# Layer-0 mixtures: the gate travels with the sorted rows, and the gathers add into the residual in place

**Profile.** How to read it: one execution, slowest core, us unless ns; L and a number is a source line. 1 busy time by engine, 2 the same in 40 slices (tenths; PEclk the granted TensorE clock), 3 DMA queues, 4 the chain that set the end, 5 groups by cost and what they waited for, 6 DMA issues and landing times. The chain is left out here.

```text
span 1289.6 us, 22014 instructions
## 1 busy us (share of the span) xinstructions
PE 898.3 (70%) x5920; PEld 751.4 (58%) x5921; DVE 672.5 (52%) x2407; ACT 485.3 (38%) x989; POOL 549.0 (43%) x543
## 2 busy tenths in 40 slices
PE   4038704866116917999889466899996879998891
PEld 3026603656105716689779454676674757897891
DVE  6763235876673346414334352487786753243442
ACT  4004304645102413535334224454541663443350
POOL 1027072100007163537776510676672007377754
PEclk9559957987657967999999767899996999999996
DMA  5914320000003310113222400000000002132227
GB/s 191 413 47 129 84 53 9 1 1 1 1 2 104 109 52 25 47 40 86 78 76 80 128 23 1 1 1 1 0 1 27 40 1 65 47 84 74 81 65 205
DMA packets 84889, 79.81 MB, mean 62 GB/s; under 512 B 12912, under 2 KB 76144, under 8 KB 83536
## 3 DMA queue, kind: packets, MB, share of 16 engines
q1 hardware_dynamic: 71504, 50.09, 13.7%
q0 software_dynamic: 13312, 28.86, 6.8%
HBM read 42.26 MB, written 36.64 MB: 61 GB/s over the span
## 5 line engine op out<-in xcount | busy, mean ns | idle before, releaser
L1053 POOL DMA_INDIRECT token_y<-b_y,b_goes_to x142 | 138.8, 977 | 94.4 <-ACT b_y L718 62.7
L627 PE MATMUL bank<-b_bxT,b_bw 128*128 128x128 f32 x1136 | 154.8, 279 | 24.7 <-DVE b_bxT L888 24.6
L627 PEld LDWEIGHTS bank<-b_bxT,b_bw 128*128 128x128 f32 x1136 | 137.8, 192 | 33.7 <-DVE b_bxT L888 33.5
L636 PE MATMUL bank<-w2B,b_hT 128*128 x1136 | 150.7, 276 | 0.0
L1047 POOL DMA_INDIRECT sorted_a<-xn,a_pos x64 | 62.7, 980 | 197.0 <-DVE a_pos L846 178.2
L1047 POOL DMA_INDIRECT sorted_b<-xn,b_pos x128 | 125.9, 984 | 38.8 <-issue 36.6
L636 PEld LDWEIGHTS bank<-w2B,b_hT 128*128 128x128 f32 x1136 | 138.0, 192 | 0.6
L711 ACT ACTIVATE b_hT<-bank 128x512 f32<-128x512 f32 x142 | 84.8, 597 | 113.3 <-PE bank L627 107.2
L888 DVE COPY b_bxT<-bank 128x128 f32<-128x128 f32 x142 | 40.8, 287 | 139.1 <-PE bank L620 139.0
L1069 POOL DMA_INDIRECT a_got<-slot_y,a_pos x64 | 61.3, 957 | 81.6 <-DMA slot_y<-a_y 62.7
L718 ACT ACTIVATE b_y<-bank,b_gate_in 128x128 f32<-128x128 f32 x142 | 52.1, 367 | 58.8 <-PE bank L636 58.4
(11 more groups left out here) (451 smaller groups left out, 2032.5 us busy)
## 6 DMA issues: line engine op xcount, KB each, us to landing
b_rows_in<-sorted_b SPq DMA_DIRECT2D x142, 65.0 KB, 1.9
b_got<-token_y SPq DMA_DIRECT2D x32, 256.0 KB, 5.3
a_rows_in<-sorted_a SPq DMA_DIRECT2D x78, 64.0 KB, 1.9
slot_y<-a_y SPq DMA_DIRECT2D x78, 64.0 KB, 1.6
sorted_b<-xnT SPq DMA_DIRECT2D x4, 1170.0 KB, 22.9
w1B<-in_b_w SPq DMA_DIRECT2D x2, 2048.0 KB, 13.6
sorted_a<-xnT POOLq DMA_DIRECT2D x4, 640.0 KB, 12.0
wconv<-in_m_conv SPq DMA_DIRECT2D x1, 2304.0 KB, 9.7
```

The source lines that it names most:

```text
L627: last = pe.matmul(bank[2 + q][:, c * P:(c + 1) * P], bw1[k % DEEP][:, c * P:(c + 1) * P], bxT[q][:], start=True, stop=True)
L636: last = pe.matmul(bank[6 + q][:, 0:D], hT[q][:, c * P:(c + 1) * P], w2[:, bass.ds(e, 1), c, :], start=(c == 0), stop=(c == NC - 1))
L1053: pool.indirect_dma_start(token_y, bass.IndirectOffsetOnAxis(ap=goes_to[j % GROUP][:], axis=0), y[j % GROUP][:], None) \
```

**Starting point.**

| | us |
|---|---|
| kernel, median of 3 runs | 1293.29 |
| the profiled execution, its own time | 1291.41 |
| its span in the trace | 1289.6 |
| TensorE busy | 898.3 (70%) |
| VectorE busy | 672.5 (52%) |
| GpSimd busy | 549.0 (43%) |
| ScalarE busy | 485.3 (38%) |
| the 64 gathers of both phases, GpSimd busy (L1069) | 61.3 |
| the 64 scatters of both phases, GpSimd busy (L1047) | 62.7 |

**Computes.**

```python
def _L0_ffn_ref(x, Wg, W1, W2):          # T = 4096 tokens, E = 8, hidden 256
    ...
    tok2exp = jnp.where(assigned, jnp.argmax(masked, axis=0), jnp.argmax(pT, axis=0))
    weights = jnp.take_along_axis(probs, tok2exp[:, None], axis=1)[:, 0]
    for e in range(E):
        gate = jnp.where(tok2exp == e, weights, 0.0)
        h = jax.nn.gelu(xt @ W1[e], approximate=False) @ W2[e]
        out = out + gate[:, None] * h
...
x = x + 0.5 * _L0_ffn_ref(_layernorm(x, axis=-1), L0_ffn_Wg, L0_ffn_W1, L0_ffn_W2)
x = x + _L0_attn_ref(...)
x = x + 0.5 * _L0_ffn_ref(_layernorm(x, axis=-1), L0_ffn_Wg, L0_ffn_W1, L0_ffn_W2)
x = x + 0.5 * _L1_ffn_ref(...)
```

**Modification.** Each sorted row of the layer-0 mixture grows from 128 to 129 numbers, and its last one is the halved gate, which VectorE writes into the normed rows' spare column. ScalarE scales a block's result by that column as it copies it out of PSUM. The gathers no longer land in four buffers: each adds to its tile of X during the DMA (`compute_op=ALU.add`), and VectorE only measures the new rows. The gathers' semaphores are those of the scatters, eight of sixteen. The load of a block's rows now waits until the result of the block eight before it was copied, since that copy reads the gate from the row buffer.

```diff
-ROW = D + 2
+ROW_A, ROW = D + 1, D + 2
-        sorted_a = nc.dram_tensor("sorted_a", [(TILES + E) * P, D], F32, kind="Internal").ap()
+        sorted_a = nc.dram_tensor("sorted_a", [(TILES + E) * P, ROW_A], F32, kind="Internal").ap()
...
+            def gathered(b):
+
+                return landed[b], landed0[b] + 16 * BT
...
-                rows_in = [t(f"rows_in{k}", [P, ROW if shared else D]) for k in range(GROUP)]
+                rows_in = [t(f"rows_in{k}", [P, ROW if shared else ROW_A]) for k in range(GROUP)]
...
                                 wait(act, y_stored[k], 16 * i + stored0[k])
-                                act.activation(y[k][:], bank[6 + q][:, 0:D], ACT.Copy).then_inc(y_copied[q], 1)
+                                act.activation(y[k][:], bank[6 + q][:, 0:D], ACT.Copy, scale=rows_in[k][:, D:D + 1]).then_inc(y_copied[q], 1)
...
-                            v.tensor_scalar(gate[0][:], gate[0][:], 0.5, None, ALU.mult).then_inc(picked, 1)
+                            v.tensor_scalar(xn[:, :, D], gate[0][:], 0.5, None, ALU.mult).then_inc(picked, 1)
...
                         def add_gathered(b):
-                            v.wait_ge(gathered[b % GATHERS], gathered0 + 16 * BT * (b // GATHERS + 1))
-                            for k in range(BT):
-                                v.scalar_tensor_tensor(X[:, BT * b + k, :], got[b % GATHERS][:, k, :], gate[0][:, BT * b + k:BT * b + k + 1],
-                                                       X[:, BT * b + k, :], ALU.mult, ALU.add).then_inc(used, 1)
-                            v.wait_ge(used, BT * (b + 1))
+                            v.wait_ge(*gathered(b))
                             for k in range(BT):
                                 last = v.bn_stats(stats[:, BT * b + k, :].unsqueeze(1), X[:, BT * b + k, :].unsqueeze(1))
...
-                            wait(sp, tagged[q] if shared else turned[q], n + 1 - GROUP // 2)
+                            wait(sp, tagged[q] if shared else y_copied[q], n + 1 - GROUP // 2)
...
-                                                    xn[:, tile, 0:ROW if shared else D], None).then_inc(landing(n)[0], 16)
+                                                    xn[:, tile, 0:ROW if shared else ROW_A], None).then_inc(landing(n)[0], 16)
...
                             for b in range(BATCHES):
-                                if b >= GATHERS:
-                                    pool.wait_ge(used, BT * (b - GATHERS + 1))
                                 for k in range(BT):
                                     tile = BT * b + k
-                                    pool.indirect_dma_start(got[b % GATHERS][:, k, :], None, slot_y,
-                                                            bass.IndirectOffsetOnAxis(ap=pos[0][:, tile:tile + 1], axis=0)) \
-                                        .then_inc(gathered[b % GATHERS], 16)
+                                    pool.indirect_dma_start(X[:, tile, :], None, slot_y,
+                                                            bass.IndirectOffsetOnAxis(ap=pos[0][:, tile:tile + 1], axis=0), compute_op=ALU.add) \
+                                        .then_inc(gathered(b)[0], 16)
```

More of the change, by code:

```diff
@@ L61 @@
 DEEP = 4
-GATHERS = 4
 SH_BANK = (0, 1, 2, 6)
@@ L231, in ahead_of @@
             return None if isinstance(j, int) and j == BATCHES - 1 else (j + 1, 1 - p)
-        landed, gathered = [sem(f"landed{k}") for k in range(RING)], [sem(f"gathered{k}") for k in range(GATHERS)]
+        landed = [sem(f"landed{k}") for k in range(RING)]
         sent_back = [sem(f"sent_back{k}") for k in range(GROUP)]
-        done = dict(landed=0, gathered=0, sent_back=[0] * GROUP)
+        done = dict(landed=[0] * RING, sent_back=[0] * GROUP)
         x_loaded, zeroed, cleared_a, cleared_b = [sem(f"x_loaded{k}") for k in range(4)], sem("zeroed"), sem("cleared_a"), sem("cleared_b")
@@ L467, in moe @@
                     s(n) for n in ("prob_ready", "prob_turned", "counted", "summed", "thr_ready", "thr_spread", "ties_ready", "ties_summed", "digit"))
-                gathered0 = done["gathered"]
-                done["gathered"] += 16 * BT * BATCHES // GATHERS
             pos_ready, experts_known = s("pos_ready"), s("experts_known")
-            landed0 = done["landed"]
-            done["landed"] += 16 * W // RING
+            landed0 = [n + 16 * W // RING for n in done["landed"]]
+            done["landed"] = [n + (16 * BT if not shared and k < BATCHES else 0) for k, n in enumerate(landed0)]
             stores = [16 * (TURNS if k < LAST else TURNS - 1) for k in range(GROUP)]
@@ L488, in landing @@
             def landing(n):
-                return landed[n % RING], landed0 + 16 * (n // RING + 1)
+                return landed[n % RING], landed0[n % RING] - 16 * (W // RING - n // RING - 1)
+            def gathered(b):
+                return landed[b], landed0[b] + 16 * BT
             with scope:
@@ L519, in moe @@
                 y = [t(f"y{k}", [P, D]) for k in range(GROUP)]
-                got = [t(f"got{k}", [P, BT, D]) for k in range(SLOTS if shared else GATHERS)]
+                got = [t(f"got{k}", [P, BT, D]) for k in range(SLOTS if shared else 0)]
                 front = Front(scope, f"{name}_next", True, wgB, (6, 7), 2) if name == "a1" else None
@@ L1029, in _ @@
                             for k in range(4):
-                                pool.dma_start(sorted_a.rearrange("(k p t) d -> k p (t d)", k=4, p=P)[k], zeros[:, 0:(TILES + E) // 4 * D]) \
+                                pool.dma_start(sorted_a.rearrange("(k p t) d -> k p (t d)", k=4, p=P)[k], zeros[:, 0:(TILES + E) // 4 * ROW_A]) \
                                     .then_inc(cleared_a, 16)
```

**Effect.** Slower: a run takes 2.8% more time than it did.

The changed kernel took 1329.36 us (median of 4 runs, 1328.68 to 1332.21) against 1293.32 us before (4 runs). The ratio is 1.0281, with a 95% interval of 1.0261 to 1.0301. That is 36 us, far outside the predicted range of 1290.0 to 1304.0 us.

A forecast was written before the change was run, and what follows sets the result against it. GpSimd alone was taken to pace the end of both layer-0 mixtures with its gathers. From 1293.3 us, minus 2.3 for multiply-adds, plus 1.5 for the add and 0.2 for copies: 1292.7 us, range 1290.0 to 1304.0.

The forecast's parts named there:

- What bounds the stretch: End of both layer-0 mixtures: GpSimd alone sets the pace with 32 gathers; seven of eight VectorE multiply-add batches are hidden.
- What the add costs: Last gather of each phase: reading the destination and adding costs half a microsecond to one, 1 to 2 us in all.
- the strongest way to slower: All 64 gathers exposed if GpSimd writes descriptors longer: 0.3 us more each gives 19 us, 1312 us; slower overall given 0.35.
- The case of an add that costs nothing: Accumulating gathers at no extra cost: 1291.0 us, still within 0.2%; further savings would need shorter gathers.
- The tail: End of each phase: removing the last multiply-adds saves 1.17 us, 2.3 in all; the add's extra round eats most of it.
- The gate's travel: Gate carried in the rows: only each phase's last scaled copy counts, 0.2 us together; gate write and longer rows cost nothing visible.
- The new wait of the row loads: Row loads wait on a copy eight blocks back, for which the queue has by then waited with its stores.
- the copy's 90 ns: ScalarE's scaled copy of block results, 367 ns against 277: does not set the end, since ScalarE idles for TensorE around it.

**Why the prediction was wrong.**

The prediction was 1292.7 us, no change; the kernel took 1329.36 us against 1293.32, 36 us more. The main cause is that a gather which adds in the DMA holds GpSimd for 1.54 us where a plain one holds it for 0.95 us, and all 64 gathers lie on the path to the end, issued back to back. That is 64 x 0.591 = 37.8 us, and 35.5 us once the 2.3 us of VectorE's multiply-adds are taken off. Leaving out the add and nothing else brought the kernel from 1329.36 to 1291.55 us, also 37.8 us (that the two agree to the tenth is luck, as runs of one kernel differ by a few us). With only the gathers changed to accumulating ones, which also takes VectorE's multiply-adds out, and with the gate left out, the kernel took 1327.61 us against 1293.59.

**What bounds the stretch: right.** The prediction said that GpSimd alone sets the pace at the end of each mixture and that VectorE's multiply-adds hide behind it in seven of eight batches. The trace after confirms it: with the multiply-adds gone, VectorE waits 6.5 us ahead of a batch instead of 3 us, and each of the two stretches of 32 gathers grew with GpSimd's time, from 39.1 to 57.3 us.

**What the add costs: the step that failed.** The sum charged the add only once in each phase, as half a microsecond to one on the landing of the last gather, and left the other 62 at the price of plain ones. Its own reading of the bound should have forbidden that: in a stretch that GpSimd paces, the instruction that is changed is the pacing one, and the rows had no price for it. A longer GpSimd time did stand in the prediction as the strongest way to slower, but at 0.3 us each, half of the measured 0.59, and even the 1312 us that this gave lay outside the stated range, which ended at 1304.0 us. (The case of an add that costs nothing was given as 1291.0 us; by the prediction's own terms it is 1291.2.)

The time does not go by the data moved: gathers with half the bytes held GpSimd for the same 1542 ns. Whether GpSimd works through all of it or waits a fixed while for something, no run here separates. It is mostly a price for each instruction: with half the rows the accumulating gather took 1414 ns and the plain one 904, so the extra fell from 591 only to 510 ns. The trace shows another form of transfer, too: the software queue's packets rose by 112 for each gather of 128 rows, and by 48 ((16384 - 13312) / 64) for each of 64 rows. In both sizes that is the number of rows less 16; with the add gone the queue was back at 13,312, for 128 rows and for 64. The counts by size say the same: a plain gather moves in 16 packets, an accumulating one in one packet for each row. This growth with the rows is not what costs GpSimd most, since 64 packets more brought only 128 ns. The Trainium skill, Perfetto Trace Analysis, section "DMA Instruction — SWDGE (GPSIMD)", says that the profiler's end for such an instruction is the end of writing descriptors, not of moving data; the run with half the bytes agrees, unchanged at 1542 ns while the landing came 0.2 us earlier. The Trainium skill, DMA: Bandwidth & Descriptors, section "Anatomy of one DMA — SWDGE (gpsimd) path", calls descriptor generation "small, variable"; here it was 0.95 us for a plain gather and 1.54 us for an accumulating one, and the measurement decides.

**The tail: right in sum, by another cause.** The prediction said that the last batch's multiply-adds, 1.17 us a phase, would go and that half a microsecond to one more on the last gather's landing, for an extra round of reading and adding, would eat most of this, a net of -0.8 us. From the last gather's start to the next phase's first VectorE operation, a0 went from 5.71 to 4.96 us and a1 from 12.55 to 12.01: -1.29 us together. An accumulating gather lands 3.3 us after issue against 2.5. So 0.8 us, as estimated, but 0.59 of it is the GpSimd time that the prediction left out, and only 0.2 lies on the rest of the way, where it had put all of it.

**The gate's travel: too low, and small in the sum.** Scaled copy, longer rows and the new wait were put at 0.2 us. With plain gathers and VectorE's adds the kernel that carries the gate took 1295.26 us against 1292.91, 2.3 us more, and the interval of the ratio (1.0013 to 1.0038) leaves out 1. Two other comparisons point the same way without being clear of the noise: the changed kernel and the one with accumulating gathers and no gate stand 36.0 and 34.0 us above the kernel before, and plain gathers over X left 1.4 us less than before where the tail alone should give 2.3. So these three put it at one to two microseconds and a half, some 0.2% of the kernel, with intervals that reach from nothing to five. How this divides is open, but two things can be said. The new wait of the row loads asks for nothing new by the order of the program: the same queue has waited for that copy two blocks earlier, with a store. And the copy's 90 ns were probably not hidden everywhere, though the prediction read that from one copy: of the 39 steps of gelu that alternate with the copies in the first mixture, ScalarE waited for TensorE ahead of 33 before, ahead of 36 with accumulating gathers and no gate, and ahead of only 26 in the changed kernel.

**What to carry to other kernels.**

Where one engine paces a stretch with many small instructions of one kind, price a change to that kind by its count first: 0.59 us more on each of 64 gathers was 37.8 us. Moving an add from VectorE into an indirect DMA moved it from an engine that sat idle 3 us in every batch to the one that paced them all; a batch of four gathers then costs GpSimd 2.4 us more and saves VectorE 1.17 us, so by these numbers it can pay only where GpSimd has slack. If no row shows the new form of an instruction, its price belongs in the range.

**What the runs showed of the hardware.**

- An indirect gather of 128 rows of 512 bytes from HBM into SBUF held GpSimd for 951 ns; with an add into SBUF, 1542 ns. With 64 rows the two took 904 and 1414 ns. Rows cost little in either kind (47 and 128 ns for 64 more); the instruction costs most.
- Row width did not count: 1542 ns at 256 bytes a row as at 512.
- Landing in the residual itself instead of a buffer cost nothing (951 ns, 2.5 us to landing).
- An accumulating gather of 128 rows showed 112 more packets in the queue than a plain one, one of 64 rows 48 more; the counts by size give 16 packets for a plain gather and one for each row for an accumulating one.
- Behind GpSimd's part an accumulating gather took little longer: from the end of GpSimd's part to landing 1.76 us against 1.55 us (3.3 - 1.54 and 2.5 - 0.95).
